# A decoder layer with an expert feed-forward: sixteen whole expert blocks computed between the pieces of the last group's routing

**Trace summary.** The page is one execution under the profiler, slowest core; times in us unless marked ns, Lnnn a source line. Parts: engine busy times, 40 slices in busy tenths (PEclk is TensorE's granted clock), DMA queues, the critical chain, the costliest instruction groups (busy, mean ns, idle before and its releaser), DMA issues.

```text
span 923.3 us, 24289 instructions
## 1 busy us (share of the span) xinstructions
PE 776.9 (84%) x6735; PEld 661.4 (72%) x6735; DVE 650.7 (70%) x1838; ACT 596.7 (65%) x1213; POOL 574.3 (62%) x755
## 2 busy tenths in 40 slices
PE   2679998999899989998998883179999999999950
PEld 1456776777677767776776662179999999999950
DVE  1578998988998899899989773334545455555543
ACT  2468886878688977888685762136666666666630
POOL 7465554778658888888877777724555555555430
PEclk9889998999999999999998999579999999999985
DMA  9931110112011111201111013232222223333339
GB/s 213 387 122 17 18 17 2 26 31 41 1 18 40 32 24 26 40 25 26 32 38 24 14 44 133 67 80 61 69 68 63 67 54 105 98 100 101 98 94 306
DMA packets 125882, 65.13 MB, mean 71 GB/s; under 512 B 65627, under 2 KB 119105, under 8 KB 125536
## 3 DMA queue, kind: packets, MB, share of 16 engines
q1 hardware_dynamic: 107952, 41.69, 18.4%
q0 software_dynamic: 8704, 17.00, 5.6%
q10 hardware_dynamic: 9136, 5.35, 1.9%
HBM read 33.29 MB, written 31.75 MB: 70 GB/s over the span
## 4 chain that ended last, share of the span: by engine, by line
PE 52%; DVE 20%; issue 11%; ACT 6%; POOL 6%; DMA 3%; SPq 2%; DVEq 0%; POOLq 0%; ACTq 0%
PE S L419 14%; PE PT L430 13%; PE bank L721 6%; PE bank L593 5%; DVE S L1457 3%; POOL expert_rows L1307 3%; ACT v L1033 2%; PE S L681 2%; PE PT L702 2%; PE bank L599 2%; PE bank L410 2%; PE bank L732 2%; DVE st L1376 2%; DVE z L1478 1%; PE bank L615 1%
## 5 line engine op out<-in xcount | busy, mean ns | idle before, releaser
L486 POOL DMA_INDIRECT y_rows<-x_hg,xt x144 | 143.2, 995 | 150.1 <-DVE x_hg L444 125.7
L419 PE MATMUL S<-xtT,hs_hn 128*128 128x128 f32 x1152 | 159.3, 282 | 0.3
L1307 POOL DMA_INDIRECT expert_rows<-row,slot x128 | 130.8, 1022 | 45.3 <-issue 42.3
L430 PE MATMUL PT<-xb_xbeta,z 128*128 128x128 f32 x1152 | 152.8, 276 | 0.0
L419 PEld LDWEIGHTS S<-xtT,hs_hn 128*128 128x128 f32 x1152 | 142.2, 194 | 5.5 <-issue 1.3
L430 PEld LDWEIGHTS PT<-xb_xbeta,z 128*128 128x128 f32 x1152 | 141.1, 193 | 0.0
L471 ACT COPY xb_xbeta<-w_s 128x512 f32 x144 | 89.0, 618 | 72.9 <-PE PT L430 65.2
L473 ACT ACTIVATE z<-S 128x512 f32<-128x512 f32 x144 | 86.0, 597 | 55.7 <-PE S L419 55.7
L451 DVE COPY hs_hn<-w_s 128x512 f32 x144 | 61.5, 427 | 83.3 <-PE S L419 43.9
L721 PE MATMUL bank<-w_s,v 128*64 128x128 f32 (+1 forms) x1536 | 100.0, 279 | 6.2 <-DVE ao L1489 6.2
L1468 DVE SCALAR_TENSOR_TENSOR z<-S,mclip 128x1024 f32<-128x1024 f32 (+1 forms) x128 | 96.3, 794 | 7.5 <-PE PT L702 4.8
(11 more groups left out here) (189 smaller groups left out, 1535.2 us busy)
## 6 DMA issues: line engine op xcount, KB each, us to landing
xt<-expert_rows SPq DMA_DIRECT2D x144, 65.5 KB, 1.8
y_rows<-zeros SPq DMA_DIRECT2D x16, 512.0 KB, 5.9
xs<-x SPq DMA_DIRECT2D x16, 256.0 KB, 3.8
w_s<-w SPq DMA_DIRECT2D x2, 2048.0 KB, 10.2
qT_cT<-y_rows SPq DMA_DIRECT2D x16, 256.0 KB
w_s<-y_rows SPq DMA_DIRECT2D x16, 256.0 KB, 4.4
out<-w_s ACTq DMA_DIRECT2D x16, 256.0 KB, 4.9
y_rows<-x_hg,xt POOLq DMA_INDIRECT x144, 2.3
```

The costliest lines, as they stand in the source:

```text
L419: ins = pe.matmul(S[:, slot % 4, c * BLK:(c + 1) * BLK], w1_e[:, slot % 2, c * P:(c + 1) * P], xtT[:, slot % 2, :], start=True, stop=True)
L430: ins = pe.matmul(PT[slot % 2][:, 0:P], hT[:, slot % 4, c * BLK:(c + 1) * BLK], w2_e[:, slot % 2, c * P:(c + 1) * P], start=(c == 0), stop ...
L486: pool.indirect_dma_start(out=y_rows[kt], out_offset=bass.IndirectOffsetOnAxis(ap=xt[:, slot, P:P + 1].bitcast(U32), axis=0), in_=ys[:, sl ...
L1307: pool.indirect_dma_start(out=expert_rows, out_offset=bass.IndirectOffsetOnAxis(ap=slot[:, k % 4, v, n:n + 1], axis=0), in_=row[:, g % ROW ...
```

**Old kernel.**

- time, median of 3: 927.81 us (926.27 to 927.82)
- the profiled execution: 925.06 us, span 923.3 us
- PE, busy: 776.9 us, 84% of the span
- DVE, busy: 650.7 us, 70%
- ACT, busy: 596.7 us, 65%
- POOL, busy: 574.3 us, 62%
- PE busy in 540 to 570 us, by tens: 6.72, 6.18, 5.57 us
- PE busy in 570 to 610 us, by tens: 2.14, 1.94, 0.37, 7.51 us
- granted PE clock in the same: 1.00 up to 570 us, then 0.63, 0.50, 0.50, 0.66
- PE busy in 700 to 750 us: 50.00 us

**Computes.**

```python
x = x + attn(layernorm(x))            # linear attention, 16 heads, with a layer norm of its own
x = x + xattn(layernorm(x), ctx)      # softmax cross attention, 77 keys, 16 heads
x = x + ffn(layernorm(x))

def ffn(x):                           # N = 8192 tokens, E = 8, K = 2, C = int(1.25 * N / E * 2)
    probs = softmax(x_flat @ router_w.T)
    top_v, top_i = top_k(probs, 2); top_v = top_v / sum(top_v)
    for k in range(2):
        pos = place of the token among those of its expert, in order of tokens
        keep = pos < C
        h = gelu(einsum('ech,ehf->ecf', expert_in, w1))    # 128 -> 512
        y = einsum('ecf,efh->ech', h, w2)                  # 512 -> 128
        out = out + y[token] * gate * keep
```

**Modification.** FIRST is the number of rounds of 8 blocks, at the start of each list, that are unrolled: three instead of two. The last iteration of the first stage is gone; its pieces (`between`) stand at steps 1 to 15 of the unrolled blocks. The first 16 blocks come from a table of its own (`early_table`): only blocks that groups 0 to 12 have filled whole, of the first list; the general table leaves them out. The first list is sent for groups 13 and 14 behind the gates of batch 5, and for group 15 at step 7; the second list of these three groups is sent one tile per step at steps 12 to 23. The eight tails of the first list are written at step 14, those of the second one per step from step 16. For blocks 0 to 23 ScalarE, not VectorE, copies the transposed rows out of PSUM. The transposed rows and the four S buffers share four banks of PSUM, two and two. w2 gets memory that the linear attention used, and is loaded once that is over.

```diff
-FIRST = 2
+FIRST = 3
+EARLY = 16
...
+BEFORE = BATCHES[-2][0]
+SCATTER = {1: [0], 2: [1], 4: [2], 5: [3], 6: [4], 7: [5], 8: [6], 9: [7], 10: [8], 11: [9], 12: [10, 11], 13: [12]}
...
+        linear = sb("linear", [P, 9 * T * P + T])
+        w2_s = linear[:, 0:E * FC * P]
+        xnT, eq, rq = [linear[:, m * T * P:(m + 1) * T * P] for m in range(3)]
+        ek, rk, kk, cx = [linear[:, m * T * P:(m + 1) * T * P].rearrange("p (b h) -> p b h", b=T) for m in range(3, 7)]
+        kvb = linear[:, 7 * T * P:7 * T * P + T * (2 * P + 1)].rearrange("p (b h) -> p b h", b=T)
...
-            for i in range(LAST):
+            for i in range(LAST - 1):
...
-        def ffn(eng, body, last):
+                   .then_inc(tails_in[r // E], 16)
+
+        def nothing(*_):
+            pass
+
+        def ffn(eng, body, last, between, before_loop=nothing):
 
             for k in range(2):
                 for step in range(RING * FIRST):
+                    if k == 0:
+                        between(step)
+                        if step == EARLY:
+                            before_loop()
                     body(k, step // RING, step % RING)
                 with eng.Fori(FIRST, NBLK // RING) as r:
...
         def ffn_load(sp):
-            sp.wait_ge(tables_ready, 1)
-            sp.wait_ge(tails_in, E * 16)
+            sp.wait_ge(early_ready, 1)
             for m in range(ROWS):
-                sp.wait_ge(sent[m], (NG // ROWS * 2 - (m == (NG - 1) % ROWS)) * T * 16)
+                sp.wait_ge(sent[m], (1 + (m < BEFORE % ROWS)) * T * 2 * 16)
             sp.wait_ge(cleared, CLEARS * 16)
+
+            def between(step):
+                if step == EARLY - 2:
+                    write_tails(sp, range(E))
+                if EARLY <= step < EARLY + E:
+                    write_tails(sp, [E + step - EARLY])
+
+            def whole_list():
+                sp.wait_ge(tables_ready, 1)
+                sp.wait_ge(tails_in[0], E * 16)
+                for g in range(BEFORE, NG):
+                    sp.wait_ge(sent[g % ROWS], 3 * T * 16)
 
             def body(k, r, u):
                 slot, used, _, j, n = block_at(k, r, u, 0)
-                if isinstance(r, int) and (k, r, u) == (0, 1, 0):
-                    write_tails(sp, range(E, NREG))
                 if isinstance(r, int) and (k, r, u) == (1, 0, 0):
-                    sp.wait_ge(tails_in, NREG * 16)
-                    sp.wait_ge(sent_last, T * 16)
+                    sp.wait_ge(tails_in[1], E * 16)
+                    sp.wait_ge(sent_last, (NG - BEFORE) * T * 16)
                 at_least(sp, y_sent[slot], used * 16)
-                at = sp.value_load(entry(k, j), min_val=0, max_val=EMPTY)
+                at = sp.value_load(row_of(k, r, j), min_val=0, max_val=EMPTY)
                 sp.dma_start(xt[:, slot], expert_rows[ds(at, BLK), :]).then_inc(xt_in[slot], 16)
...
@@ -406,17 +441,23 @@
 
                     slot, used, _, _, n = t
                     pe.wait_ge(xt_in[slot], (used + 1) * 16)
-                    at_least(pe, xtT_ready, n - 1)
-                    pe.transpose(bank[slot % 2][:, 0:P], xt[:, slot, 0:P], ident[:]).then_inc(xt_used, 1)
+                    if isinstance(r, int) and n < RING * FIRST:
...
-                    at_least(pe, hT_ready, n - 3)
+                    if isinstance(r, int) and n < RING * FIRST:
+                        pe.wait_ge(xtT_begun, n + 1)
+                    else:
+                        pe.wait_ge(xtT_ready, n + 1)
...
-                    dve.wait_ge(xt_used, n + 1)
-                    dve.tensor_copy(xtT[:, slot % 2, :], bank[slot % 2][:, 0:BLK]).then_inc(xtT_ready, 1)
+                    if isinstance(r, int) and n < RING * FIRST:
+                        if n == RING * FIRST - 1:
+                            dve.wait_ge(xtT_begun, RING * FIRST)
+                            dve.tensor_copy(begun_all[:], ones[:, 0:1]).then_inc(xtT_ready, RING * FIRST)
+                    else:
+                        dve.wait_ge(xt_used, n + 1)
...
+            dve.wait_ge(early_ready, 1)
+            dve.wait_ge(hg_ready, NG)
+            dve.wait_ge(x1_kept, NG)
+            dve.wait_ge(xn2_ready, NB)
+            ffn(dve, body, 3, between, lambda: dve.wait_ge(tables_ready, 1))
+
+        def ffn_scalar(act, between):
             def body(k, r, u):
+                t = block_at(k, r, u, 0)
+                if t is not None and isinstance(r, int) and t[4] < RING * FIRST:
+                    slot, n = t[0], t[4]
+                    act.wait_ge(xt_used, n + 1)
+                    act.copy(xtT[:, slot % 2, :], S[:, 2 + slot % 2, 0:BLK]).then_inc(xtT_begun, 1)
...
+            def whole_blocks():
+                dve.wait_ge(counted, (len(BATCHES) - 2) * COUNT)
+                step(dve.tensor_tensor(full[:], carry[:, 0:E], e_f[:, 0, 0, :], ALU.subtract))
+                step(dve.tensor_scalar(full_i[:], full[:], float(CAP), None, ALU.min))
+                step(dve.tensor_scalar(full_i[:], full_i[:], BLK.bit_length() - 1, None, ALU.arith_shift_right))
+                step(dve.tensor_copy(full[:], full_i[:]))
+                step(dve.tensor_tensor_scan(past1[:, 0], ones[:, 0:E], full[:], 0.0, ALU.mult, ALU.add))
+                step(dve.tensor_scalar(upto[:, 1:E + 1], past1[:, 0], float(EARLY), None, ALU.min))
+
+            def whole_rows():
+                step(dve.tensor_tensor(taken[:, 0, 0:E], upto[:, 1:E + 1], upto[:, 0:E], ALU.subtract))
+                step(dve.tensor_scalar(past1[:, 0], upto[:, 1:E + 1], j_f[:], None, ALU.is_le))
+                step(dve.tensor_tensor(past1[:, 1], past1[:, 0], taken[:, 0, 0:E], ALU.mult))
+                step(dve.tensor_reduce(tab1[:, 1:3], past1[:], AX.X, ALU.add))
+                step(dve.tensor_scalar(tab1[:, 0:1], tab1[:, 2:3], j_f[:], -float(BLK), ALU.subtract, ALU.mult))
+                dve.scalar_tensor_tensor(out=tab1[:, 0:1], in0=tab1[:, 1:2], scalar=float(REG), in1=tab1[:, 0:1],
+                                         op0=ALU.mult, op1=ALU.add).then_inc(tab1_ready, 1)
+
+            def left_over():
+                step(dve.tensor_scalar(at_j[:, 0:1], j_f[:], -float(EARLY), None, ALU.add))
+                step(dve.tensor_tensor(at_row[:, 0:1], at_j[:, 0:1], taken[:, 0, 0:1], ALU.add))
+                step(dve.tensor_scalar(at_row[:, 0:1], at_row[:, 0:1], float(BLK), None, ALU.mult))
+                dve.tensor_copy(at_j[:, 1:2], j_f[:]).then_inc(early_steps, 1)
+                dve.tensor_scalar(at_row[:, 1:2], j_f[:], float(BLK), float(E * REG), ALU.mult, ALU.add)\
+                   .then_inc(early_steps, 1)
+
+            return whole_blocks, whole_rows, left_over
...
+                if k == len(BATCHES) - 2:
+                    pe.wait_ge(tab1_ready, 1)
+                    pe.transpose(dst[0:3, 3 * P:4 * P], tab1[:], ident[:])
                 pe.matmul(dst[:, w:2 * w], ones[:], hot[:, 0:w], start=True, stop=True).then_inc(done, 1)
...
             iterations(body)
-            for m in range(BANKS):
-                pe.wait_ge(freed[m], sum(1 for n, _ in USES[m::BANKS] for g in range(NG) if live(n, g)))
-
-            pe.wait_ge(tab_ready, 1)
-            pe.transpose(bank[0][0:4, 0:P], tab[:, 4:8], ident[:]).then_inc(tabT_filled, 1)
-            ffn_tensor(pe)
+            output_T(NG - 1, 3)
+
+            def between(step):
+                if step == 1:
+                    heads_T(NG - 1)
+                if step == 2:
+                    heads_out(NG - 1)
+                if step == 5:
+                    x3n_T(NG - 1)
+                if step == 6:
+                    router(NG - 1)
+                if step == 9:
+                    rank_in_tile(NG - 1)
+                if step == 14:
+                    after(pe, freed, "ranks", NG - 1)
+                    pe.wait_ge(tab_ready, 1)
+                    m, _ = use_of("ranks", NG - 1)
+                    pe.transpose(bank[m][0:4, 0:P], tab[:, 4:8], ident[:]).then_inc(tabT_filled, 1)
+
+            ffn_tensor(pe, between)
...
-            after(sp, filled, "pv3", NG - 1)
-            sp.dma_start(w2_s[:], w2).then_inc(ffn_in, 16)
-            write_tails(sp, range(E))
+            for name in ("q", "kp0", "kp1", "kv0", "kv1", "cT"):
+                after(sp, filled, name, NG - 1)
+            sp.wait_ge(ek_ready, NG)
+            sp.wait_ge(rk_ready, NG)
+            sp.wait_ge(kk_ready, NG)
+            sp.wait_ge(qT_ready, NG)
+            sp.dma_start(w2_s, w2).then_inc(ffn_in, 16)
...
-            ffn_scalar(act)
+
+            def between(step):
+                if step == 4:
+                    norm3(NG - 1)
+                if step == 5:
+                    x3n_T(NG - 1)
+                if step == 9:
+                    gate_exp(NG - 1)
+
+            ffn_scalar(act, between)
...
-                    for v in range(2):
-                        for b in range(T):
-                            n = (g - BATCHES[k][0]) * T + b
```

(188 more changed lines are left out.)

50 lines of the change are left out of this document (24 added, 26 removed).

**Effect.** Run time went down by 1.5%.

| | before | after |
|---|---|---|
| median | 927.04 us (923.61 to 927.82, 4 runs) | 912.34 us (911.0 to 913.54, 4 runs) |
| ratio | | 0.9848, 95% interval 0.9816 to 0.988 |
| span of the profiled execution | 923.3 us | 910.4 us |
| TensorE's transpose of block 0 | 601.98 us | 569.47 us |
| of block 12 | 629.69 us | 608.92 us |

What follows compares the result with a forecast made beforehand. TensorE was taken to bound the second stage, behind a hole. Starting 36 us earlier, less 6 us for pieces, gives 30; less 12 us of waits, plus 2 us for the clock, gains 20: 907 us, range 895 to 919 us.

Steps and rivals of the forecast that it cites:

- the first block comes 36 us earlier: Start of the second stage: with the early table, TensorE's first block can start near 566 us, not 602 us.
- group 15's pieces take some 6 us of TensorE: First unrolled blocks: group 15's interleaved pieces take some 6 us of TensorE, leaving 30 us gain without new waits.
- The 5 us for GpSimd: GpSimd's wait at step 7 and two sends a step from step 12 reach TensorE through slot reuse: about 5 us.
- The 6 us for SyncE's eight tails: SyncE writes eight tails in a row before loading block 14, and block 16 waits for the last: about 6 us.
- The 2 us for a clock that doesn't fall in the hole: With the hole before the first block filled, TensorE's clock doesn't fall there: some 2 us gained.
- The 1 to 2 us for ScalarE's copies: ScalarE's copies of transposed rows barely fit; with two reloads of its function table, 1 to 2 us allowed as loss.
- The forecast gain of 20 us: Whole kernel: 30 us from the earlier start, less 12 us of new waits, plus some 2 us for the clock.
- The strongest way to the other side: First 24 steps: GpSimd, SyncE, VectorE waits make each about 3.5 us, not 1.95, eating 37 us; near 934 us; slower: 0.06.

**Why the direction was right and the gain smaller.**

**The main cause of the measured outcome** is the hole on TensorE between the values of group 15 (the last group of the first stage) and the first block of 128 rows of the second. Before, TensorE was busy for only 4.45 of the 30 us from 570 to 600 us; after, it works off the first 12 blocks there. With the pieces of group 15 put back ahead of the first block the kernel took 924.58 us against 912.34 us: 12.2 of the 14.7 us gained hang on the interleaving alone (11.0 us by the ratios to the kernel before).

**That the first block comes 36 us earlier** was right. It came 32.5 us earlier in the profiled run, in which the first stage ended 2.45 us late, and 36.2 us earlier (565.83 against 601.98 us) when the same kernel was profiled again.

**That group 15's pieces take some 6 us of TensorE** had the stretch too cheap, and for another reason than their size. From block 0 to block 11 TensorE took 29.65 us, where 11 blocks at the 1.90 us between two blocks that nothing holds up are 20.9 us: 8.75 us more. The pieces' own matmuls took only 4.2 us of it, some at the lower clock. Behind the rest are waits that the sum did not have in this place: 2.28 us for ScalarE's first copy of transposed rows, which stood behind a load of the Gelu's table of 1.28 us; 0.74 us for VectorE's copy of w1 for block 7; 0.71 us for a Gelu behind another table load. And the granted clock was 0.55 of full speed from 570 to 580 us, so that eight matmuls took 2.04 us instead of 1.06. (The terms together come to more than 8.75 us, as the first two steps have fewer matmuls than a steady one.) The Trainium skill (ScalarE: Activation LUTs, section What ACT_TABLE_LOAD costs) gives 1283 ns for the load, and the trace agrees with its 1.28 us; the 1380 ns of drain that it adds were not seen here: the copy before ended at 571.46 us, the load ran from 571.48 to 572.76 us, and the next instruction began at 572.77 us.

**The 5 us for GpSimd** named the right mechanism: GpSimd stands at step 7 for group 15's places, the results behind it are sent late, and as a block is loaded into the slot of the block eight before it only once that one's result is sent, TensorE waits. The size was wrong, and this was the largest miss among the terms of the sum. From block 11 to block 13 it took 13.48 us instead of 3.80 us, 9.7 us more, of which 7.74 us are the wait and most of the rest is the halved clock behind it. With group 15's gates and list moved from step 7 to step 11, and nothing else changed, the kernel took 904.64 us and block 12 had no wait. The estimate had the two sends a step and the wait for the places (1.34 us in the trace, behind 4.71 us for the gates); it did not follow the result of block 4 through: sent at 604.07 us, landed some 2.3 us later, loaded in some 2 us more, with TensorE at 608.92 us. The Trainium skill (DMA: Bandwidth & Descriptors, section Anatomy of one DMA — SWDGE (gpsimd) path) has 2.0 us plus the bytes over 436e3 bytes per us for a DMA on this path; for 65.5 KB that makes, as an estimate, 2.15 us, and the next result's send took 2.25 us in the trace.

**The 6 us for SyncE's eight tails** (the rows that pad the eight regions of the first list) were about right in place and size: a wait of 5.28 us for block 14, and 7.4 us more than two steady blocks from block 13 to block 15. But moving the tails does not give these back: with the tails two steps earlier the kernel took 911.33 us, and with group 15's list at step 11 and the tails spread out 905.13 us against 904.64 us with the list moved alone. Behind the spread tails SyncE waited 8.2 us, in nine waits, for results to be sent. The reading that fits is that the tails fill time in which GpSimd works off what it has piled up; how much either engine holds there was not measured apart.

**The 2 us for a clock that doesn't fall in the hole** had the wrong sign. The granted clock was 0.55 in the window of the start, so mostly at 1.2 of its two levels of 1.2 and 2.4 GHz, and 0.82 and 0.84 in the windows of the two waits. Behind these two waits slow matmuls cost another 1.8 and 1.5 us. Before, the lower clock was paid for by the first two blocks and once more behind the wait for block 8 (1.7 us); it is no credit of the change.

**The 1 to 2 us for ScalarE's copies** can't be seen in the time. With VectorE making them the kernel took 910.58 us, the same within the spread, and block 0 to block 24 took 72.90 us against 73.07 us. In the trace the copies do cost: blocks 0 to 2 took 7.35 us instead of 4.49 us, behind the table load; blocks 2 to 12 took 1.55 us less with them, so that the two nearly cancel.

**Left out of the sum** was that the kernel before had a wait of its own in this stretch: SyncE wrote the second list's eight tails in one go ahead of block 8. From block 7 to block 9 the kernel before took 8.70 us instead of 3.80 us; the change writes them one per step, and these 4.9 us are gone.

The account by the traces, in us, from block 0 to block 24, against 24 blocks at 1.90 us (45.6 us): before 51.15, which is 5.6 over; after 73.07, which is 27.5 over (8.75 to block 11, 9.7 to block 13, 7.4 to block 15, 1.7 to block 24). So 21.9 of the 32.5 us are given back and 10.6 are left; 1.9 us more come in the 120 blocks behind, where eight blocks of the first list's loop take 15.38 us instead of 15.66 us. That makes 12.5 us between the two profiled executions, whose spans differ by 12.9 us. The forecast gain of 20 us, where 14.7 were measured, thus missed in the size of the waits and of the start. That the time still came out within the forecast range owes something to luck: the 4.9 and the 1.9 us were not in the sum, and without them the time would be near 919 us, an estimate from these figures, at the upper end of that range.

The strongest way to the other side, each of the first 24 steps at 3.5 us, was not so far off: they took 3.04 us on average (73.07 over 24).

**What to carry to other kernels.**

Work that is moved into another engine's idle time brings its waits along: an in-order queue that stops for a late piece also stops everything ready behind it, so put the piece at the step where its input is known, not where it could first be wanted (7 us here for moving one piece by four steps). Follow a buffer's reuse through to its next load, all landings included, before sizing such a wait. And when two waits lie one behind the other, don't add what each would give back; remove the first and look what is behind the second.

**What the runs showed of the hardware that was not expected.**

One wait of TensorE amid dense work was enough for the granted clock to fall, and the work behind it pays: eight matmuls took 1.92 us behind the waits of 7.74 and 5.28 us, and behind the 3.08 us of the kernel before, and 1.06 us again one or two blocks later. ScalarE's table load (1.28 us) showed no time before or behind it beyond some 0.02 us; what it cost TensorE came from the copy and the Gelu that stood behind it (2.28 and 0.71 us of wait).
